# Second layer's causal attention: scores made twice, once by query and once by key, from row groups of TensorE

**Trace summary.** One profiled execution on the slowest core, in us unless ns is written; L12 is line 12 of the kernel. 1 busy time (PEld: TensorE's weight loads), 2 busy tenths in 40 slices (PEclk: granted clock), 3 DMA queues, 4 the chain that ended last, 5 costly groups with the idle time before them and its releaser, 6 DMA issues. The chain is left out here.

```text
span 973.6 us, 18992 instructions
## 1 busy us (share of the span) xinstructions
PE 665.6 (68%) x6876; PEld 506.5 (52%) x6876; DVE 630.6 (65%) x1684; ACT 338.3 (35%) x767; POOL 367.8 (38%) x498
## 2 busy tenths in 40 slices
PE   1677777877844574899999985074687733596674
PEld 1266555645623453677778775043575522255453
DVE  3763666666569573777777752756546648795795
ACT  1664111121121153567666632121134412551431
POOL 1450343334340355345555227426616630030231
PEclk9978676576556686799999999566889975878996
DMA  2000000000000400030000215174275442000000
GB/s 52 1 1 1 3 2 3 2 3 3 2 12 1 75 1 5 1 115 10 8 5 8 71 59 157 47 130 125 86 192 159 136 115 57 0 1 1 5 22 16
DMA packets 66286, 41.23 MB, mean 42 GB/s; under 512 B 11888, under 2 KB 64192, under 8 KB 66208
## 3 DMA queue, kind: packets, MB, share of 16 engines
q1 hardware_dynamic: 62432, 32.43, 13.4%
q0 software_dynamic: 3776, 7.78, 2.3%
HBM read 26.72 MB, written 13.47 MB: 41 GB/s over the span
## 5 line engine op out<-in xcount | busy, mean ns | idle before, releaser
L1665 ACT ACTIVATE l1a_weights<-l1a_score,l1a_low_top 128x128 f32<-128x128 f32 (+1 forms) x256 | 90.2, 424 | 38.4 <-DVE l1a_low_top L1697 34.3
L1697 DVE TENSOR_REDUCE l1a_low_top<-l1a_score 128x2 f32<-128x512 f32 (+1 forms) x96 | 66.1, 689 | 53.5 <-PE l1a_score L1574 52.6
L1529 POOL TENSOR_TENSOR l1a_q_of<-l1a_q_rows,l_quad_of 128x1024 fp32r<-128x1024 f32 x32 | 59.8, 1893 | 37.9 <-ACT l1a_q_rows L1654 37.9
L1720 DVE COPY l1a_weightsT<-l1a_flip 128x512 f32<-128x512 f32 x96 | 65.4, 681 | 0.8 <-PE l1a_flip L1609 0.6
L1571 PE MATMUL l1a_score<-l1a_k_rows,l1a_q_of 128*128 128x128 f32 (+1 forms) x256 | 53.3, 313 | 18.3 <-ACT l1a_weights L1665 10.6
L1209 POOL DMA_INDIRECT l_done<-l2e_done,l2r_rows x47 | 44.9, 955 | 43.9 <-DVE l2e_done L2412 43.3
L1609 PE MATMUL l1a_flip<-eye,l1a_weights 128*128 128x128 f32 x384 | 59.3, 278 | 0.1
L1571 PEld LDWEIGHTS l1a_score<-l1a_k_rows,l1a_q_of 128*128 128x128 f32 x256 | 38.4, 201 | 33.3 <-ACT l1a_weights L1665 20.8
L1609 PEld LDWEIGHTS l1a_flip<-eye,l1a_weights 128*128 128x128 f32 x384 | 47.4, 145 | 3.1 <-issue 0.8
L802 POOL TENSOR_TENSOR l0s_shared<-l0s_own,l0s_grown 128x512 f32<-128x512 f32 x16 | 17.2, 1072 | 80.3 <-ACT l0s_grown L792 80.3
L1192 POOL DMA_INDIRECT l_rows<-l2r_sent,l2r_slot x32 | 30.9, 965 | 28.9 <-DVE l2r_slot L1176 16.3
(11 more groups left out here) (524 smaller groups left out, 1933.7 us busy)
## 6 DMA issues: line engine op xcount, KB each, us to landing
l2e_wgu<-in_l_wgu SPq DMA_DIRECT2D x47, 128.0 KB, 2.1
l1e_w<-in_l_w SPq DMA_DIRECT2D x46, 128.0 KB, 2.2
l_rows<-l2r_rows SPq DMA_DIRECT2D x1, 3055.0 KB, 17.2
l2e_wd<-in_l_wd SPq DMA_DIRECT2D x47, 64.0 KB, 2.1
l2r_rows<-l_rows SPq DMA_DIRECT2D x3, 780.0 KB, 7.4
l2e_mixed<-l_done SPq DMA_DIRECT2D x8, 256.0 KB, 5.2
l_rows<-l1r_rows SPq DMA_DIRECT2D x1, 1483.5 KB, 10.7
l1r_rows<-l_rows SPq DMA_DIRECT2D x3, 387.0 KB, 4.2
```

Source lines behind the costliest of these rows:

```text
L1529: nc.gpsimd.tensor_tensor(q_of[i][:, 4 * g:4 * g + 4, :], rep(q_rows[:, g, :], 1, 4), rep(lat.quad_of[:, 0, 0:4], 2, L), ALU.mult).then_in ...
L1665: last = nc.scalar.activation(weights[s % 2][:, n * width:(n + 1) * width], score[s % 2][:, n * width:(n + 1) * width], ACT.Exp, bias=low_ ...
L1697: nc.vector.tensor_reduce(low_top[:, s % 2, 0:len(heads)], score[s % 2][:, :].rearrange("p (h k) -> p h k", k=key_tiles * P), AX.X, ALU.ma ...
L1720: nc.vector.tensor_copy(weightsT[s % 4][:, :], flip[s % 2][:, :]).then_inc(moved, 1)
```

**Old kernel.**

| what | number |
|---|---|
| time, three runs | 978.15, 982.42 and 982.47 us, median 982.42 us |
| the profiled execution | 975.29 us, span 973.6 us |
| busy over the span | PE 665.6, PE weight load 506.5, VectorE 630.6, ScalarE 338.3, GpSimd 367.8 us |
| 366 to 381 us, ahead of the attention | PE 7.16 of 15.00 us, granted clock 0.65 |
| 381 to 405 us, first sequence | PE 17.29, VectorE 11.06, ScalarE 12.47, GpSimd 13.79 of 24.00 us, granted clock 0.65 |
| 451 to 474 us, a later sequence | PE 21.94, weight load 18.41, VectorE 17.81, ScalarE 15.51, GpSimd 13.70 of 23.00 us, granted clock 1.00 |
| 543 to 570 us, last sequence and the end | PE 23.51, VectorE 18.40 of 27.00 us, granted clock 1.00 |
| mask product, 128x256 bf16 | mean 285 ns, 64 of them; 128x512: 432 ns, 32 of them |
| exponential, 128x128 and 128x256 | 375 and 474 ns, 128 of each |
| copy out of PSUM on ScalarE, 128x512 | 586 ns, 16 of them |

**Reference program.**

```python
scores = jnp.einsum('bhqd,bhkd->bhqk', q, k) * scale
causal = jnp.triu(jnp.full((t, t), -jnp.inf, dtype=scores.dtype), k=1)
attn = jax.nn.softmax(scores + causal, axis=-1)
ctx = jnp.einsum('bhqk,bhkd->bhqd', attn, v_c)
out = jnp.einsum('bhtd,od->bhto', ctx, W_O)
return out.transpose(0, 2, 1, 3).reshape(b, t, d)
```

**Change tried.** Everything of a head is now done in a group of four heads and in both directions. Scores by query (queries on partitions) serve the maxima alone and run five groups ahead; scores by key (keys on partitions) are made a second time, and the exponential of them is what the values multiply, so that no transpose and no copy of weights is left. The maxima are negated, split in two parts, transposed once per sequence, and added to the scores by key by a product with a 0/1 matrix (`pick_top`). Each head's product reads its 32 partitions alone; `q_of` and GpSimd's masking go away. Every bank begins with its causal mask, written by TensorE for the 256 columns of a pair of tiles, and the products of four row groups stand behind one another. The block is written out for all 32 groups, without the loop over sequences.

```diff
-        self.high, self.low = sb("high", [D, 2, L], F32R), sb("low", [D, 2, L], F32R)
+        self.high, self.low = ([sb(f"{n}{i}", [D, 2, L], F32R) for i in range(2)] for n in ("high", "low"))
...
-    STEPS = 4 + 8
-    ROUNDS = (2, 4, 6, 8)
+    GROUPS = 4 * B
+    AHEAD = 5
+    RING = 3
+    WIDE = 3 * P
...
+        q_rows, k_rows = ([sb(f"{n}{i}", [P, 4, L], F32R) for i in range(RING)] for n in ("q_rows", "k_rows"))
+        weights = [sb(f"weights{i}", [P, 2, WIDE]) for i in range(4)]
+        tops = [sb(f"tops{i}", [P, H, 3]) for i in range(2)]
+        top_wide = sb("top_wide", [P, TPB, 4, 32], F32R)
+        topT = [sb(f"topT{i}", [P, WIDE], F32R) for i in range(2)]
+        pick_rows, pick_top = sb("pick_rows", [P, 4]), sb("pick_top", [P, 4, P], F32R)
+        ctx_sb = [sb(f"ctx{i}", [P, 4, L]) for i in range(2)]
+        rsum, part = sb("rsum", [P, TPB, H]), sb("part", [P, TPB, D])
+        by_query, by_key = ps("by_query", [P, 2, CH]), ps("by_key", [P, 4, CH])
+        ctx_ps, side = ps("ctx_ps", [P, CH]), ps("side", [P, CH])
+        earlier, totals = ctx_ps[:, L:L + NT * E1], ctx_ps[:, L + NT * E1:L + 2 * NT * E1]
+        out_ps = side[:, 0:TPB * (D + H)].rearrange("p (t d) -> p t d", t=TPB)
...
+        pairs = (by_query[:, :, :], by_key[:, 0:2, :], by_key[:, 2:4, :])
+        EARLY = 2 * AHEAD
+        def pair_of(unit):
+            return pairs[unit % 3] if unit < EARLY else pairs[0]
...
-                def masks(b, i):
-                    for g in range(4):
-                        pool.wait_ge(rows_taken, b * 4 + (g // 2 + 1))
-                        nc.gpsimd.tensor_tensor(q_of[i][:, 4 * g:4 * g + 4, :], rep(q_rows[:, g, :], 1, 4),
-                                                rep(lat.quad_of[:, 0, 0:4], 2, L), ALU.mult).then_inc(q_staged, 1)
...
+                def of_queries(k, s):
+                    b, g = divmod(k, 4)
+                    q, kk = q_rows[b % RING], k_rows[b % RING]
+                    unit = 2 * k + s
+                    bank = pair_of(unit)
+                    back = 3 if unit < EARLY else 1
+                    if unit >= back:
+                        pe.wait_ge(topped, unit - back + 1)
+                    if g == 0 and s == 0:
+                        pe.wait_ge(rows_taken, 4 * (b + 1))
+                    def mask(a):
+                        nc.tensor.matmul(bank[:, a, P:WIDE], core.eye16[:, :], causal[:, 0:2, :], start=True, stop=False,
+                                         skip_group_check=True)
+                    def second(a):
+                        rows = row_tile(2 * (1 - s) + a)
+                        nc.tensor.matmul(bank[:, a, 0:L], q[rows, g, P:L], kk[rows, g, :], start=False, stop=False, skip_group_check=True)
+                    def first(a):
+                        rows = row_tile(2 * (1 - s) + a)
+                        return nc.tensor.matmul(bank[:, a, L:WIDE], q[rows, g, 0:P], kk[rows, g, 0:P], start=False, stop=True, skip_group_check=True)
+                    return mask, second, first
+                def of_keys(k, s):
+                    b, g = divmod(k, 4)
+                    q, kk = q_rows[b % RING], k_rows[b % RING]
+                    if k:
+                        pe.wait_ge(exped, 2 * k + s - 1)
+                    if g == 0 and s == 0:
+                        pe.wait_ge(tops_kept, b + 1)
+                    def mask(a):
+                        nc.tensor.matmul(by_key[:, 2 * s + a, 0:L], causal[:, 0, :], rep(core.eye16[:, :], 1, 2), start=True, stop=False,
+                                         skip_group_check=True)
+                    def second(a):
+                        rows = row_tile(2 * s + a)
+                        nc.tensor.matmul(by_key[:, 2 * s + a, 0:P], kk[rows, g, P:L], q[rows, g, P:L], start=False, stop=False, skip_group_check=True)
+                    def first(a):
+                        rows = row_tile(2 * s + a)
+                        nc.tensor.matmul(by_key[:, 2 * s + a, P:WIDE], kk[rows, g, 0:P], q[rows, g, :], start=False, stop=False, skip_group_check=True)
+                    def lower(a):
+                        rows = row_tile(2 * s + a)
+                        return nc.tensor.matmul(by_key[:, 2 * s + a, 0:WIDE], pick_top[rows, g, :], topT[b % 2][rows, :], start=False, stop=True,
+                                                skip_group_check=True)
+                    return mask, second, first, lower
+                def only_queries(k, s):
+                    for write in of_queries(k, s):
+                        for a in range(2):
+                            last = write(a)
+                    last.then_inc(query_made, 1)
+                def step(k, s):
+                    if k + AHEAD < GROUPS:
+                        query_mask, query_second, query_first = of_queries(k + AHEAD, s)
+                        for a in range(2):
+                            query_mask(a)
+                    key_mask, key_second, key_first, key_lower = of_keys(k, s)
+                    for a in range(2):
+                        key_mask(a)
+                    if k + AHEAD < GROUPS:
+                        for a in range(2):
+                            key_second(a)
+                            query_second(a)
+                        for a in range(2):
+                            key_first(a)
+                            last = query_first(a)
+                        last.then_inc(query_made, 1)
+                    else:
+                        for a in range(2):
+                            key_second(a)
+                        for a in range(2):
+                            key_first(a)
+                    for a in range(2):
+                        last = key_lower(a)
+                    last.then_inc(key_made, 1)
+                def sums(k):
+                    b, g = divmod(k, 4)
+                    pe.wait_ge(exped, 2 * k + 2)
+                    if k == 0:
+                        pe.wait_ge(route.placed, 1)
+                    else:
+                        pe.wait_ge(ctx_taken, k)
+                    if b and g == 0:
+                        pe.wait_ge(v_staged, 2 * b)
+                    for t in range(TPB):
+                        for j in range(4):
+                            w = weights[(2 * k + j // 2) % 4][:, j % 2, :]
+                            last = nc.tensor.matmul(ctx_ps[row_tile(j), t * P:L], v_of[b % 2][:, t, 4 * g + j, :],
+                                                    w[:, P:WIDE] if t == 0 else w[:, 0:P], start=t == 0, stop=t == TPB - 1, skip_group_check=True)
                     last.then_inc(summed, 1)
+                def turn_tops(b):
+                    pe.wait_ge(tops_low, b + 1)
+                    for n, tile in enumerate((1, 0, 1)):
+                        last = nc.tensor.transpose(side[:, n * P:(n + 1) * P], top_wide[:, tile, :, :].rearrange("p j c -> p (j c)").bitcast(F32),
+                                                   core.eye[:, :])
+                    last.then_inc(tops_turned, 1)
...
+                for r in range(4):
+                    set_rows_out(0, r, by_key[:, r, :])
+                for unit in range(EARLY):
+                    only_queries(unit // 2, unit % 2)
+                    if unit == 2:
+                        route.count(pe, earlier, totals)
+                    if 3 <= unit < 8:
+                        pe.wait_ge(rows_taken, unit + 1)
+                        set_rows_out(1 + (unit - 3) // 4, (unit - 3) % 4, side)
+                pe.wait_ge(rows_taken, 9)
+                turn_tops(0)
+                pe.wait_ge(picks_ready, 1)
+                for k in range(GROUPS):
+                    b, g = divmod(k, 4)
+                    later, r = rounds_of(k)
+                    step(k, 0)
+                    if g == 3:
+                        if b + 1 < B:
+                            if later < B + 1 and k + 8 < GROUPS:
+                                pe.wait_ge(rows_taken, k + 9)
+                            else:
+                                pe.wait_ge(rows_taken, GROUPS)
+                            if b:
+                                pe.wait_ge(out_taken, b)
+                            turn_tops(b + 1)
+                    elif later < B:
+                        if g == 0:
+                            pe.wait_ge(tops_kept, b + 1)
+                        pe.wait_ge(rows_taken, k + 9)
+                        if g == 2 and b:
+                            pe.wait_ge(out_taken, b)
+                        set_rows_out(later, r, side)
+                    step(k, 1)
+                    if k:
+                        sums(k - 1)
+                    if g == 1 and b:
+                        pe.wait_ge(rows_taken, min(k + 10, GROUPS))
+                        pe.wait_ge(tops_kept, b + 1)
+                        project(b - 1)
+                    if g == 3 and later < B:
+                        pe.wait_ge(tops_kept, b + 2)
```

(233 more changed lines are left out.)

65 lines of the change are left out of this document (30 added, 35 removed).

**Estimate beforehand.** The prediction took a nearly full TensorE to bound the attention: start near 397 us, 27 groups at 5.0 us, five at 3.3 us, 3 us of end, ending at 552 against 568 us. About 16 us saved gives 966 us, range 944 to 992.

**Effect.** The kernel now needs 2.4% more time.

| | median | lowest to highest | runs |
|---|---|---|---|
| before | 977.87 us | 971.67 to 982.76 | 10 |
| changed | 1008.35 us | 994.78 to 1013.55 | 10 |

The ratio to the kernel before is 1.0237, with a 95% interval of 1.0183 to 1.0290. Half of the changed kernel's runs lie over 1.5% above its fastest; the ratio leaves these slow runs out and the medians do not, so the loss is about 23 us by the ratio and 30 us by the medians. The profiled execution of the changed kernel took 1014.89 us, at the slow end of its runs, and its span is 1013.1 us.

What follows compares the result with a forecast made beforehand.

Steps and rivals of the forecast that it cites:

- early cold clock take or give little: Whole kernel: unrolling and the early cold clock were to change little beside about 16 us saved, giving 966 us.
- the rival: Attention: half-empty products and waits drop the clock to 0.65; a group costs about 6.5 us, kernel some 1005 us; slower 0.18.
- the sum: Attention: start near 397 us, 27 groups at 5.0 us, five at 3.3 us, 3 us of end: 552 us, against 568.
- The start: Attention's start: five groups of maxima precede the first exponential, so groups start near 397 us, not 388; 9 us lost.
- The price of a group: Attention, four heads: 4.8 us of TensorE, 5.2 us with the bank wait, 4.8 us with row groups side by side.
- The wait for the single pair of banks for scores by query: First half of each attention group: ends waiting for the one pair of banks while VectorE reduces 768 columns, about 0.5 us.
- Row groups do run side by side: Attention's score products: overlap of row groups would make a group 4.8 us; without overlap, 5.2 us.
- VectorE, ScalarE and GpSimd had less to do: Attention: 65.4 us of copies and GpSimd's 59.8 us go away; ScalarE and VectorE stay near 3 us a group.

**Why the prediction was wrong.**

**The main cause.** The changed kernel is slower because TensorE ran much of the attention at half clock. Once per sequence it stood idle for 1.53 us, ahead of the transposes of the maxima. Behind that gap the granted clock went from 1.00 to 0.50 and stayed there for some 7 to 17 us. A half group (two heads by key, two by query) takes 2.1 us at full clock and 3.1 to 3.5 us at half. With twenty unread products in the same gap the clock stayed at 1.00 and the kernel took 975.33 us instead of 1008.35, with the wait as long as before. With the gap removed, by letting ScalarE round the maxima before an exponential instead of after it, it took 966.64 us, ratio to before 0.984 (0.977 to 0.992).

The profiled executions part the loss. From the first to the last exponential of the attention the changed kernel took 193.6 us, with the gap filled 159.2 us, with the gap removed 148.2 us: some 34 us for the clock and 11 us for the gaps themselves. The profiled execution of the changed kernel is the slowest of its runs, but the others agree: their granted clock, as a mean over the whole span, is 0.734 to 0.763, against 0.772 to 0.791 with the gap filled and 0.771 to 0.789 with it removed.

**The step that failed: "early cold clock take or give little".** The prediction added up 966 us from groups at full clock, counted a cold clock only for the start and there as little, and had a lower clock in the groups only as the rival, at 1005 us and a chance of 0.18. That rival is what happened. That its number comes so near (1008.35 us) is in part luck: it put the clock at 0.65 and a group at 6.5 us, and the profiled execution showed 0.74 in 430 to 550 us and 6.1 us a group, with a later start and 4 us more behind the attention. Its wording was half right: it blamed half-empty products and waits together. The runs part them. With products over all 128 partitions the clock still fell behind six of seven gaps (0.93 on average instead of 0.74); with row-group products but no gap, once it had come up, it did not fall again in the attention. So the gap makes it fall. The half-empty products go with a slow return: in 480 to 495 us TensorE was busy 15.00 of 15.00 us and stayed at 0.50, and in 381 to 405 us it was busy 23.00 of 24.00 us at 0.50, where full-height products had 0.90.

**The gap was missing in the sum.** The prediction counted the transposes of the maxima as a few products and did not follow who makes their input. It is a chain: product, exponential 0.81 us, rounding 0.34 us, low part 0.27 us, transposes. Seven of these gaps are 10.7 us by themselves, even if the clock had stayed.

**The start: 397 us forecast, 404.8 us measured.** Ahead of the first group only the maxima of the first five groups are made, and this prologue ran at 0.50 throughout. From its first mask product (385.3 us) to the first product by key it took 19.5 us. With full-height products at 0.90 it took 14.8 us (381.8 to 396.6 us), so the clock cost about 5 us. The other 3 us are a prologue that began later in this execution: with the gap removed, and the same prologue, it began at 382.4 us and again took 19.5 us.

**The price of a group: 4.8 to 5.2 us forecast; right at full clock.** Without the gap a sequence takes 19.5 us, or 4.9 us a group (22 us a sequence before). The wait for the single pair of banks for scores by query was forecast at 0.5 us a group; without the gap TensorE waited 12.3 us in 26 places for it, 0.47 us each. That the kernel without the gap also comes to the forecast's 966 us is in part luck, as its groups start at 401.9 us, 5 us late. Row groups do run side by side. On the timeline of the changed kernel four products over four row groups start within 0.01 us, and the next ones 0.16 us later:

```profile
501.06 0.32 PE L1617 MATMUL l1a_by_key<-l1a_q_rows,l1a_k_rows 32*128 32x128 f32 x1
...
501.06 0.38 PE L1595 MATMUL l1a_by_query<-l1a_k_rows,l1a_q_rows 32*128 32x256 f32 x1
...
501.06 0.32 PE L1617 MATMUL l1a_by_key<-l1a_q_rows,l1a_k_rows 32*128 32x128 f32 x1
...
501.07 0.38 PE L1595 MATMUL l1a_by_query<-l1a_k_rows,l1a_q_rows 32*128 32x256 f32 x1
...
501.22 0.34 PE L1621 MATMUL l1a_by_key<-l1a_q_rows,l1a_k_rows 32*128 32x256 f32 x2
```

The Trainium skill, in "TensorE: Matmul & The Clock Gate", Part 3 on packing small matmuls, says that products with 32 rows in distinct row groups run concurrently, with about 4 ns from start to start. The trace agrees: 501.06 to 501.07 us for four of them. The same page of the Trainium skill, under "A second HAM failure mode: psum-queue depth-cycling", tells of a kernel in which frequent short idle times between groups of products made the clock swing between its two levels. The trace agrees in part: a gap of 1.53 us once per sequence made it swing, while the frequent waits of 0.47 us did not.

**VectorE, ScalarE and GpSimd had less to do, as forecast, and the time did not follow.** In 430 to 550 us VectorE's busy time fell from 92.54 us before to 43.74 us, ScalarE's from 80.93 to 50.60 us, GpSimd's from 63.39 to 21.47 us. What VectorE and ScalarE cost the changed kernel is not their amount of work but its order, which makes the gap of 1.53 us.

**What stays open.** Why this gap makes the clock fall is not shown, and its length alone does not decide it. Waits of 0.47 us on average in nearly every group left the clock at 1.00, and so did single ones of 1.26 us without the gap and of 1.47 us in the kernel before. In the kernel with full-height products the clock was untouched by one gap of 1.53 us, at 471 us, and fell behind the six others.

**What to carry to other kernels.**

Before summing TensorE's work at its full clock, look for the longest single wait of TensorE in the new order, and follow who makes its input: an engine that does a small helper step behind its large one makes such a gap for nothing. If a stage has just one, move the helper step ahead, or put unread products into the wait. A stage in which TensorE's busy share is the same but the granted clock lower has lost time that no row of busy time shows; compare the products done per stretch.

**What the runs showed of the hardware.**

- Busy time did not tell the clock: 15.00 of 15.00 us busy with row-group products and masks left it at 0.50 (480 to 495 us), and 23.00 of 24.00 us as well (381 to 405 us). With full-height products of the same columns it was 0.90 in that second stretch, at a smaller busy time of 20.18 us (one profiled execution of each).
- With the gap gone the clock held 1.00 for 120 us at 108.56 us busy, on the very same row-group products that left it at 0.50 in the changed kernel.
- Unread products can hold the clock over a wait: 140 of 128 columns in bf16, twenty of them in 1.29 us, saved 33 us by the medians and 28 us by the ratios.
- The scatter of the changed kernel's time, 994.78 to 1013.55 us, is wider than with the gap filled (969.02 to 980.82 us). The run of 994.78 us had a mean granted clock of 0.763 and the one of 1013.55 us 0.734, so the clock's return would explain it; this was not traced over several executions.
